# The mask of a cross-attention kernel spread ahead of the first projection, and one bank of scores moved behind four others

## The chip, the cores and the metric

The kernel runs on all eight cores of one Trainium2 chip. The cores share nothing while they run: each has one of the two batch rows and a quarter of its tokens. The metric is the device time of the slowest core, in microseconds (us), as the median of several runs. The profile is of one execution, read on its slowest core unless a core is named. TensorE is PE in the profile (its weight loads PEld), VectorE is DVE, ScalarE is ACT, GpSimd is POOL, SyncE is SP.

## The reference, cut to what matters

```
x = x + cross_attention(layernorm(x), ctx, mask)   # 16 query heads, 8 key/value heads of 128, 2048 context rows
x = x + state_space_block(layernorm(x))
x = x + mixture_of_experts(layernorm(x))

def cross_attention(t, c, mask):
    q, k, v = t @ Wq, c @ Wk, c @ Wv               # k and v serve two query heads each
    scores = where(mask, q @ k.T / sqrt(128), -inf)
    return nan_to_num(softmax(scores)) @ v @ Wo
```

Everything is float32, and x is 2 x 128 x 256. A core computes the window of tokens that its own 32 tokens depend on, 128 rows at most. Only the first lines of the attention are touched by the change: the layer norm of x, the projection of the first query heads, the mask as a penalty of 0 or -1e30 that is added to every score, and the scores of the first two heads.

## The kernel before, in words

Each engine has its own program, written out by hand in order, and engines wait for each other on semaphores. So an engine's order of instructions is its queue: what stands behind a waiting instruction waits too.

**Units.** A query head is a unit, n from 0 to 15, and two units share a key/value head i. The keys are never formed: the key weights are folded into the query, so that the scores of a unit are the product of the folded query with the context, transposed, 128 x 2048. These scores come in four banks of 512 columns, numbered (n, j) below. The score products run as three passes of rounded operands (high x high, high x low, low x high): PE line 457, 458 and 461. They need the high and low halves of the folded query (`qk_hi`, ACT line 874, and `qk_lo`, DVE line 1049) and of the context's bank (`ctxT_hi`, ACT line 879, and `ctxT_lo`, DVE line 1049). A bank is then scaled, masked and its row maxima taken in one DVE instruction (`mask_bank`, line 1058). When a unit has its four banks, ACT takes the exponentials, PE transposes them (`turn_probs`, line 473), and the sums over the context follow.

**The head.** SP issues the transfer of x, then the four banks of the transposed context, and more. ACT issues the first weights (`wqk`, 320 KB, line 882) and then the mask (2 KB, line 883). PE begins with 14 transposes of the identity that keep it busy (`keep_clock`, line 529, WARM_START), folds the first head's weights (`fold_weights(0)`, line 416), runs 4 more such transposes (WARM_FOLD), transposes the normalised x when DVE has it (line 640), folds the second head's weights (`fold_weights(1)`), and projects (`project_q(0)`, line 439: four matmuls for each of two heads, each head once its folded weights are copied back, by ACT at line 891 for the first and by DVE at line 1096 for the second). DVE normalises x as soon as it has come, and turns the mask into the 16 x 128 tile `bias16` only behind the copy of line 1096.

**The mask.** `bias16` holds the penalties of 16 groups of 128 columns in 16 rows. `spread_mask(j)` (line 428) makes a bank of 512 columns of it with four matmuls of 16 rows, each with one column of the identity spread over 128 columns as an operand, so that every token's row gets the same penalty. `take_pen` (ACT, line 888) or a copy on DVE (line 1108) brings the bank to `pen` in bf16, where all 16 units read it. The four banks use two PSUM banks in turn (`pen_bank`), so banks 2 and 3 wait until 0 and 1 are copied. Banks 0 and 1 are spread behind `project_q(0)`; bank 2 behind the scores of (0,1), bank 3 behind (0,2).

**The first two units.** PE's order behind the first two mask banks is (0,0), (1,0), (0,1), mask 2, (0,2), mask 3, (0,3), `project_q(1)`, (1,1), `fold_k(1)` (line 446), (1,2), (1,3), and then the transposes of unit 0. Bank (1,0) goes to a PSUM bank of its own, `tr_ps[:, 0]`, so it need not wait until (0,0) is masked. DVE makes the low halves of the four context banks, and then masks the banks (0,0) to (0,3).

Of the kernel before, what the change touches and what calls it, by code (L numbers as in the profile page):

```python
# [5 lines left out]
ALU = mybir.AluOpType  # L6
# [53 lines left out]
WARM_START, WARM_FOLD, WARM_OUT, WARM_SSM, WARM_TURN, WARM_MOE, WARM_PARTS, WARM_VAR, WARM_ACTS = 14, 4, 6, 17, 2, 11, 2, 2, 8  # L60


def cross_attention_ssm_moe(nc, x, live_row, ctx, ctx_t, mask, wqk, wvo, wv_t, win_t, small_by_row, small_by_head, wout_t, w1, w2, out):
    with ExitStack() as stack:
# [197 lines left out]
        def pen_bank(j):  # L262
            return (pv_ps[:], tr_ps[:, 1])[j % 2]
# [7 lines left out]
        def folded(h):  # L271
            return wqk_sb[:, 0, 0:KT * 2 * P].rearrange("p (k h d) -> p h k d", k=KT, h=2)[:, h]
# [133 lines left out]
        def _(pe):  # L406
# [13 lines left out]
            def spread_mask(j):  # L420

                if j == 0:
                    pe.wait_ge(pick_ok, 1)
                    pe.wait_ge(bias_ok, 1)
                if j >= 2:
                    pe.wait_ge(pen_ok[j - 2], 1)
                for s in range(4):
                    last = nc.tensor.matmul(pen_bank(j)[:, s * P:(s + 1) * P], pick16[:, 4 * j + s:4 * j + s + 1].broadcast_to([ST, P]), bias16[:],
                                            start=True, stop=True)
                last.then_inc(pen_ps, 1)  # L430
# [17 lines left out]
            def bank_scores(n, j):  # L448
                if j == 0 and n % 2 == 0:
                    pe.wait_ge(qkhi_ok, n // 2 + 1)  # L450
                if n == 0:
                    pe.wait_ge(ctxT_low, j + 1)
                if n > 0 and (n, j) != (1, 0):
                    pe.wait_ge(masked, 4 * (n - 1) + j + 1)
# [91 lines left out]
            def even_slot(n):  # L546
# [21 lines left out]
                if n == 0:  # L568
                    bank_scores(1, 0)
                bank_scores(n, 1)  # L570
                if n == 0:
                    spread_mask(2)
                turn_before(n, 0)
                turn_before(n, 1)
                bank_scores(n, 2)
                if n == 0:
                    spread_mask(3)
                bank_scores(n, 3)
# [58 lines left out]
            keep_clock(tr_ps[:, 1], WARM_FOLD)  # L637
# [4 lines left out]
            fold_weights(1)  # L642
            pe.wait_ge(xnT_ok, 1)
            project_q(0)
            for j in range(2):
                spread_mask(j)
# [182 lines left out]
        def _(act):  # L829
# [51 lines left out]

            act.dma_start(wqk_sb[:, 0], wqk[0]).then_inc(wqk_in[0], 16)
            act.dma_start(mask_u8[:], mask.rearrange("(c p) -> c p", p=P)).then_inc(mask_in, 16)
# [7 lines left out]
            nc.scalar.copy(folded(0), sc_ps[:, 0, 0:KT * P].rearrange("p (k d) -> p k d", k=KT)).then_inc(fold_ok[0], 1)  # L891
            act.wait_ge(xnT_ps, 1)
            nc.scalar.copy(xnT[:], tr_ps[:, 0, 0:KT * P].rearrange("p (k t) -> p k t", k=KT)).then_inc(xnT_ok, 1)
            high_ctxT(0)
            high_qk(0)
            high_ctxT(1)
            take_pen(0)
            high_ctxT(2)
            high_ctxT(3)
            take_pen(2)  # L900

            take_pen(3)
# [133 lines left out]
        def _(dve):  # L1036
# [14 lines left out]
            def mask_bank(n, j):  # L1051
# [3 lines left out]
                dve.wait_ge(scores, 4 * n + j + 1 + (n == 0 and j > 0))  # L1055
# [34 lines left out]
            nc.vector.tensor_copy(pick16[:], ident[0:ST, 0:ST]).then_inc(pick_ok, 1)  # L1090
            dve.wait_ge(x_in, 16)
            normalise(xn, x_sb, 1, slice(0, P))


            dve.wait_ge(fold_ps, 2)
            nc.vector.tensor_copy(folded(1), sc_ps[:, 1, 0:KT * P].rearrange("p (k d) -> p k d", k=KT)).then_inc(fold_ok[1], 1)

            dve.wait_ge(mask_in, 16)
            nc.vector.tensor_scalar(bias16[:], mask_u8[:], -1.0, -MASKED, ALU.add, ALU.mult).then_inc(bias_ok, 1)

            for j in range(NB):
                js = slice(j * BANK, (j + 1) * BANK)
                low_copy(ctxT_lo[:, js], ctxT_raw[:, js], ctxT_hi[:, js], ctxT_high, j + 1, ctxT_low)
                if j == 0:
                    low_qk(0)
                if j == 1:
                    dve.wait_ge(pen_ps, 2)
                    nc.vector.tensor_copy(pen[:, BANK:2 * BANK], pen_bank(1)).then_inc(pen_ok[1], 1)
            for n in range(NU):
# [20 lines left out]
                for j in range(NB):  # L1130
# [249 lines left out]
```

## Time and profile before

| | |
|---|---|
| median of 3 runs (lowest, highest) | 179.92 us (179.91, 180.47) |
| the profiled execution | 179.81 us |
| its span on the slowest core, core 6 | 178.1 us |
| spans of the eight cores | 177.1 to 178.1 us |
| PE busy on core 6 | 172.0 us (97%) |
| DVE, ACT, POOL busy | 118.0, 102.8, 53.6 us |

The time is the span of the slowest core and some 1.7 us around it. In the page's chain of work that ended last, followed back from the end, PE holds 92% of the span, so the kernel is one row of PE instructions with little between them. The rows further down are of that chain, of engines' instructions in order of time, and of transfers.

### The profile page before, as it was taken

Reading aid. Unit: us, or ns where it says so; the run is one execution under the profiler, and the core shown is the slowest. Engines: PE = TensorE matmul, PEld = TensorE weight load, DVE = VectorE, ACT = ScalarE, POOL = GpSimd, SP = SyncE. Lnnn points to the kernel's source line nnn. Section 1 sums busy time; section 2 is a strip of 40 time slices with the busy share of each in tenths; the row PEclk is TensorE's granted clock in tenths of the full one; section 3 lists DMA queues with packets and bytes.
Section 4 is the critical chain, followed back from the end, with each engine's and each line's share of the span. In section 5 each row is a group of like instructions: output and inputs, shape, how many; then the busy total and the mean of one; then the engine's idle time right before and its main releaser. Section 6 shows DMA issues by size and latency. Waiting matters only on the chain.

```text
span 178.1 us, 3215 instructions; the slowest of 8 cores (177.1 to 178.1 us)
## 1 busy us (share of the span) xinstructions
PE 172.0 (97%) x1196; PEld 147.0 (83%) x1196; DVE 118.0 (66%) x386; ACT 102.8 (58%) x180; POOL 53.6 (30%) x71
## 2 busy tenths in 40 slices
PE   5999999999999999999999999999999999999992
PEld 5967888979898988898898888988889898996550
DVE  1389995597587576948793868396867356674541
ACT  2266855756565847564847485658557730695630
POOL 2102999052006400830091019003700441141100
PEclk9999999999999999999999999999999999999999
DMA  5998799914000220041004000200020992000000
GB/s 133 196 265 236 266 329 303 307 73 147 0 2 4 52 95 0 2 115 36 0 0 139 12 0 2 77 0 0 2 74 4 315 276 118 4 0 0 4 0 7
DMA packets 5523, 15.99 MB, mean 90 GB/s; under 512 B 772, under 2 KB 1796, under 8 KB 5124
## 3 DMA queue, kind: packets, MB, share of 16 engines
q1 hardware_dynamic: 5332, 15.46, 29.0%
q10 hardware_dynamic: 176, 0.33, 0.5%
q8 instruction: 9, 0.15, 0.3%
q14 instruction: 6, 0.05, 0.1%
HBM read 15.76 MB, written 0.03 MB: 89 GB/s over the span
## 4 chain that ended last, share of the span: by engine, by line
PE 92%; DVE 4%; issue 1%; POOL 1%; ACT 0%; DVEq 0%; POOLq 0%
PE tr_ps L473 16%; PE pv_ps L486 15%; PE sc_ps L457 9%; PE sc_ps L461 8%; PE sc_ps L458 8%; PE pv_ps L492 7%; PE misc_ps L439 4%; PE tr_ps L529 3%; PE sc_ps L486 2%; PE misc_ps L446 2%; PE sc_ps L810 2%; PE sc_ps L696 2%; PE sc_ps L529 1%; PE misc_ps L409 1%; PE misc_ps L408 1%; PE misc_ps L410 1%
## 5 line engine op out<-in xcount | busy, mean ns | idle before, releaser
L834 ACT CAST pt<-tr_ps 128x512 fp32r<-128x512 f32 x64 | 36.7, 588 | 43.7 <-PE tr_ps L473 43.6
L1069 DVE TENSOR_TENSOR pt<-tr_ps,pt 128x512 fp32r<-128x512 f32 x64 | 43.4, 688 | 15.5 <-ACT pt L834 15.5
L1058 DVE CUSTOM_DVE_ANT_0 probs<-sc_ps,pen 128x512 f32<-128x512 f32 x63 | 42.5, 686 | 15.9 <-issue 15.9
L486 PE MATMUL pv_ps<-pt,ctx_hi 128*128 128x512 f32 x112 | 43.8, 417 | 0.0
L473 PE MATMUL tr_ps<-ident,probs 128*128 128x128 f32 x256 | 37.4, 273 | 0.1
L473 PEld LDWEIGHTS tr_ps<-ident,probs 128*128 128x128 f32 x256 | 30.6, 141 | 6.1 <-issue 1.0
L839 ACT ACTIVATE probs<-probs,nmax 128x2048 f32<-128x2048 f32 x16 | 32.2, 2010 | 1.9 <-DVE nmax L1063 1.4
L492 PE MATMUL pv_ps<-pt,ctx_lo 128*128 128x256 f32 x112 | 31.3, 280 | 0.0
L338 POOL TENSOR_TENSOR outT_lo<-outT,outT_hi 128x256 fp32r<-128x256 f32 x7 | 5.1, 730 | 77.6 <-ACT outT_hi L847 77.6
L457 PE MATMUL sc_ps<-ctxT_hi,qk_hi 128*128 128x512 f32 x63 | 28.3, 450 | 0.0
L461 PE MATMUL sc_ps<-ctxT_hi,qk_lo 128*128 128x512 f32 x63 | 24.8, 394 | 0.0
L458 PE MATMUL sc_ps<-ctxT_lo,qk_hi 128*128 128x512 f32 x63 | 24.8, 393 | 0.0
L486 PEld LDWEIGHTS pv_ps<-pt,ctx_hi 128*128 128x128 f32 x112 | 21.1, 188 | 3.8 <-issue 0.3
L492 PEld LDWEIGHTS pv_ps<-pt,ctx_lo 128*128 128x128 f32 x112 | 21.2, 190 | 0.5
L461 PEld LDWEIGHTS sc_ps<-ctxT_hi,qk_lo 128*128 128x128 f32 x63 | 11.8, 188 | 2.8
L457 PEld LDWEIGHTS sc_ps<-ctxT_hi,qk_hi 128*128 128x128 f32 x63 | 11.9, 189 | 1.5
L458 PEld LDWEIGHTS sc_ps<-ctxT_lo,qk_hi 128*128 128x128 f32 x63 | 12.0, 190 | 0.8
L345 POOL TENSOR_TENSOR yacc<-yacc,y_new 128x256 f32<-128x256 f32 x14 | 10.4, 743 | 4.8 <-ACT y_new L863 4.2
L334 POOL TENSOR_TENSOR wvo_lo<-wvo_sb,wvo_hi 128x640 fp32r<-128x640 f32 x7 | 11.0, 1568 | 0.5
L529 PE MATMUL tr_ps<-ident 128*128 128x128 f32 x49 | 8.3, 330 | 1.9 <-POOL ident L317 1.9
L529 PEld LDWEIGHTS tr_ps<-ident 128*128 128x128 f32 x49 | 7.2, 174 | 2.5 <-POOL ident L317 1.8
L332 POOL TENSOR_TENSOR wvo_hi<-wvo_sb,zero 128x640 fp32r<-128x640 f32 x7 | 8.8, 1256 | 0.4 <-DMA wvo_sb<-in_wvo 0.4
(235 smaller groups left out, 236.3 us busy)
## 6 DMA issues: line engine op xcount, KB each, us to landing
w_sb<-in_w SPq DMA_DIRECT2D x1, 3072.0 KB, 13.0
w_sb<-in_w SPq DMA_DIRECT2D x1, 2992.0 KB, 21.5
wvo_sb<-in_wvo SPq DMA_DIRECT2D x8, 320.0 KB, 3.6
wqk_sb<-in_wqk SPq DMA_DIRECT2D x7, 320.0 KB, 4.8
win<-in_win_t SPq DMA_DIRECT2D x1, 1288.0 KB, 12.5
ctxT_raw<-in_ctx_t SPq DMA_DIRECT2D x4, 256.0 KB, 7.1
wout<-in_wout_t SPq DMA_DIRECT2D x1, 512.0 KB, 8.4
wqk_sb<-in_wqk ACTq DMA_DIRECT2D x1, 320.0 KB, 3.6
```

The costliest lines, as they stand in the source:

```text
L334: pool.tensor_tensor(wvo_lo[:, i % 2], wvo_sb[:], wvo_hi[:, i % 2].bitcast(F32), ALU.subtract).then_inc(wvo_split, 1)
L457: nc.tensor.matmul(score_bank(n, j), qk_hi[:, buf, cols], ctxT_hi[:, js], start=True, stop=False)
L458: nc.tensor.matmul(score_bank(n, j), qk_hi[:, buf, cols], ctxT_lo[:, js], start=False, stop=False)
L461: nc.tensor.matmul(score_bank(n, j), qk_lo[:, buf, cols], ctxT_hi[:, js], start=False, stop=True).then_inc(scores, 1)
L473: last = nc.tensor.transpose(tr_ps[:, g % 2, s * P:(s + 1) * P], probs[:, m % 2, t * P:(t + 1) * P], ident[:])
L486: nc.tensor.matmul(pv_bank(s).rearrange("p (z h t) -> p z h t", z=2, h=2)[:, :, heads], ctx_hi[:, t], pt[s % 2][:, t].rearrange("p (z h t) ...
L492: last = nc.tensor.matmul(pv_bank(s)[:, 0:2 * P], ctx_lo[:, t], pt[s % 2][:, t, 0:2 * P], start=False, stop=(t == ST - 1))
L529: nc.tensor.transpose(bank[:, 0:P], ident[:], ident[:])
L834: nc.scalar.copy(pt[(m // 2) % 2][:, 4 * g:4 * g + 4, c:c + P], tr_ps[:, g % 2].rearrange("p (s t) -> p s t", s=4)).then_inc(turned_hi, 1)
L839: nc.scalar.activation(probs[:, n % 2], probs[:, n % 2], ACT.Exp, bias=nmax[:, n % 2:n % 2 + 1], scale=1.0, accum_out=zsum[:, n:n + 1]).th ...
L1058: nc.vector.tensor_tensor_reduce(probs[:, n % 2, js], score_bank(n, j), pen[:, js], SCALE, -3e38, ALU.add, ALU.max, mx[:, n % 2, j:j + 1]) ...
L1069: nc.vector.tensor_tensor(buf[:, t4, 2 * P + c:3 * P + c], tr_ps[:, g % 2].rearrange("p (s t) -> p s t", s=4), buf[:, t4, c:c + P].bitcast ...
```

## The change

PE: the 4 transposes of WARM_FOLD go, and mask banks 0 and 1 are spread in their place. Banks 2 and 3 are spread behind `fold_weights(1)`, ahead of `project_q(0)`. For that `pen_bank` gives the four banks four PSUM banks, those of 2 and 3 being the score banks of (0,2) and (0,3); the wait for earlier copies goes, and (0,2) and (0,3) wait until their mask bank is copied out. The scores come in the order (0,0), (0,1), (0,2), (0,3), (1,0).

ACT: the mask's transfer is issued ahead of that of the weights. The copies of mask banks 0, 2 and 3 stand further ahead: bank 0 before the copy of the transposed x, bank 2 before `high_qk(0)`, bank 3 between the high halves of context banks 2 and 3.

DVE: `bias16` is made ahead of the layer norm, behind a wait for the mask; mask bank 1 is copied between the layer norm and the copy of the second folded weights; (0,0) is masked ahead of the low half of context bank 3 rather than behind it.

```diff
-WARM_START, WARM_FOLD, WARM_OUT, ... = 14, 4, 6, ...
+WARM_START, WARM_OUT, ... = 14, 6, ...
...
         def pen_bank(j):
-            return (pv_ps[:], tr_ps[:, 1])[j % 2]
+            return (pv_ps[:], tr_ps[:, 1], sc_ps[:, 2], sc_ps[:, 3])[j]
...
             def spread_mask(j):
-                if j >= 2:
-                    pe.wait_ge(pen_ok[j - 2], 1)
...
             def bank_scores(n, j):
                 if n == 0:
                     pe.wait_ge(ctxT_low, j + 1)
+                    if j >= 2:
+                        pe.wait_ge(pen_ok[j], 1)
...
                 bank_scores(n, 0)
-                if n == 0:
-                    bank_scores(1, 0)
                 bank_scores(n, 1)
-                if n == 0:
-                    spread_mask(2)
                 turn_before(n, 0)
                 turn_before(n, 1)
                 bank_scores(n, 2)
+                bank_scores(n, 3)
                 if n == 0:
-                    spread_mask(3)
-                bank_scores(n, 3)
+                    bank_scores(1, 0)
...
             fold_weights(0)
-            keep_clock(tr_ps[:, 1], WARM_FOLD)
+            for j in range(2):
+                spread_mask(j)
             pe.wait_ge(xn_ok, 1)
...
             fold_weights(1)
+            for j in range(2, NB):
+                spread_mask(j)
             pe.wait_ge(xnT_ok, 1)
             project_q(0)
-            for j in range(2):
-                spread_mask(j)
...
+            act.dma_start(mask_u8[:], mask.rearrange("(c p) -> c p", p=P)).then_inc(mask_in, 16)
             act.dma_start(wqk_sb[:, 0], wqk[0]).then_inc(wqk_in[0], 16)
-            act.dma_start(mask_u8[:], mask.rearrange("(c p) -> c p", p=P)).then_inc(mask_in, 16)
...
             nc.scalar.copy(folded(0), ...).then_inc(fold_ok[0], 1)
+            take_pen(0)
             act.wait_ge(xnT_ps, 1)
             nc.scalar.copy(xnT[:], ...).then_inc(xnT_ok, 1)
             high_ctxT(0)
+            take_pen(2)
             high_qk(0)
             high_ctxT(1)
-            take_pen(0)
             high_ctxT(2)
+            take_pen(3)
             high_ctxT(3)
-            take_pen(2)
-
-            take_pen(3)
...
-                dve.wait_ge(scores, 4 * n + j + 1 + (n == 0 and j > 0))
+                dve.wait_ge(scores, 4 * n + j + 1)
...
+            dve.wait_ge(mask_in, 16)
+            nc.vector.tensor_scalar(bias16[:], mask_u8[:], -1.0, -MASKED, ALU.add, ALU.mult).then_inc(bias_ok, 1)
             dve.wait_ge(x_in, 16)
             normalise(xn, x_sb, 1, slice(0, P))
+            dve.wait_ge(pen_ps, 2)
+            nc.vector.tensor_copy(pen[:, BANK:2 * BANK], pen_bank(1)).then_inc(pen_ok[1], 1)
             dve.wait_ge(fold_ps, 2)
             nc.vector.tensor_copy(folded(1), ...).then_inc(fold_ok[1], 1)
-            dve.wait_ge(mask_in, 16)
-            nc.vector.tensor_scalar(bias16[:], mask_u8[:], ...).then_inc(bias_ok, 1)
             for j in range(NB):
                 low_copy(ctxT_lo[:, js], ...)
                 if j == 0:
                     low_qk(0)
-                if j == 1:
-                    dve.wait_ge(pen_ps, 2)
-                    nc.vector.tensor_copy(pen[:, BANK:2 * BANK], pen_bank(1)).then_inc(pen_ok[1], 1)
+                if j == NB - 2:
+                    mask_bank(0, 0)
...
-                for j in range(NB):
+                for j in range(1 if n == 0 else 0, NB):
```

## Rows read from the trace of the kernel before

**Rows 1.** Spans and mean granted clock, cores 2 and 6.
```profile
core 2: 177.1 us, clock 0.996
core 6: 178.1 us, clock 1.000
```

**Rows 2.** Busy time in one stretch, core 6: length, then PE and the other engines.
```profile
15.47:146.80 131.33, 131.24 (x835) 115.36 (x834) 93.83 (x294) 83.34 (x139) 46.68 (x48) 1.00 0.29 93
```

**Rows 3.** Chain that ended last, core 6: start us, us, engine and line.
```profile
5.10 0.85 PE sc_ps L416 x4
5.95 0.85 PE tr_ps L529 x4
...
7.23 0.86 PE sc_ps L416 x4
...
8.12 0.44 DVE wqk_sb L1096
...
8.60 0.71 PE misc_ps L439 x4
9.31 0.32 PE pv_ps L428 x4
...
9.86 0.43 PE sc_ps L457
...
12.15 0.32 PE pv_ps L428 x4
12.47 0.43 PE sc_ps L457
12.90 0.23 PE sc_ps L458
...
13.36 0.33 PE tr_ps L428 x4
...
14.58 0.89 PE misc_ps L439 x8
...
18.12 0.87 PE tr_ps L473 x8
```

**Rows 4.** Instructions in order of time, core 2, PE: start us, us, then the instruction.
```profile
4.89 0.63 PE L416 MATMUL sc_ps<-wqk_sb 128*128 128x128 f32 x4
...
8.84 0.50 PE L457 MATMUL sc_ps<-ctxT_hi,qk_hi 128*128 128x512 f32 x1
```

**Rows 5.** Instructions in order of time, core 6, PE, ACT and DVE.
```profile
5.59 0.41 DVE L1045 TENSOR_SCALAR xn<-x_sb,mv,rstd 128x256 f32<-128x256 f32 x1 [0.68 <-POOL rstd L323]
...
9.24 0.39 PE L428 MATMUL pv_ps<-bias,pick 16*128 16x128 bf16 x4
9.35 0.37 ACT L874 CAST qk_hi<-misc_ps 128x256 fp32r<-128x256 f32 x1 [1.19 <-PE misc_ps L439]
9.48 0.38 PE L428 MATMUL tr_ps<-bias,pick 16*128 16x128 bf16 x4
9.62 0.62 ACT L879 CAST ctxT_hi<-ctxT_raw 128x512 fp32r<-128x512 f32 x1
...
10.27 0.69 DVE L1049 TENSOR_TENSOR ctxT_lo<-ctxT_raw,ctxT_hi 128x512 fp32r<-128x512 f32 x1
...
12.69 0.68 DVE L1058 CUSTOM_DVE_ANT_0 probs<-sc_ps,pen 128x512 f32<-128x512 f32 x1
...
13.31 0.68 DVE L1058 CUSTOM_DVE_ANT_0 probs<-sc_ps,pen 128x512 f32<-128x512 f32 x1
```

**Rows 6.** DMA issues, core 6: size, us from issue (0.79, 0.79, 1.22) to landing.
```profile
wqk_sb<-in_wqk ACTq DMA_DIRECT2D x1, 320.0 KB, 3.6
x_sb<-in_x SPq DMA_DIRECT2D x1, 128.0 KB, 3.3
mask_u<-in_mask ACTq DMA_DIRECT2D x1, 2.0 KB, 4.5
```

**Rows 7.** The same view, core 1.
```profile
wqk_sb<-in_wqk ACTq DMA_DIRECT2D x1, 320.0 KB, 4.1
```

More of the change, by code:

```diff
@@ L58 @@
 EPS = 1e-5
-WARM_START, WARM_FOLD, WARM_OUT, WARM_SSM, WARM_TURN, WARM_MOE, WARM_PARTS, WARM_VAR, WARM_ACTS = 14, 4, 6, 17, 2, 11, 2, 2, 8
+WARM_START, WARM_OUT, WARM_SSM, WARM_TURN, WARM_MOE, WARM_PARTS, WARM_VAR, WARM_ACTS = 14, 6, 17, 2, 11, 2, 2, 8
 def cross_attention_ssm_moe(nc, x, live_row, ctx, ctx_t, mask, wqk, wvo, wv_t, win_t, small_by_row, small_by_head, wout_t, w1, w2, out):
@@ L1090, in _ @@
             nc.vector.tensor_copy(pick16[:], ident[0:ST, 0:ST]).then_inc(pick_ok, 1)
+            dve.wait_ge(mask_in, 16)
+            nc.vector.tensor_scalar(bias16[:], mask_u8[:], -1.0, -MASKED, ALU.add, ALU.mult).then_inc(bias_ok, 1)
             dve.wait_ge(x_in, 16)
             normalise(xn, x_sb, 1, slice(0, P))
+            dve.wait_ge(pen_ps, 2)
+            nc.vector.tensor_copy(pen[:, BANK:2 * BANK], pen_bank(1)).then_inc(pen_ok[1], 1)
             dve.wait_ge(fold_ps, 2)
             nc.vector.tensor_copy(folded(1), sc_ps[:, 1, 0:KT * P].rearrange("p (k d) -> p k d", k=KT)).then_inc(fold_ok[1], 1)
-            dve.wait_ge(mask_in, 16)
-            nc.vector.tensor_scalar(bias16[:], mask_u8[:], -1.0, -MASKED, ALU.add, ALU.mult).then_inc(bias_ok, 1)
             for j in range(NB):
```

## The prediction, made before the changed kernel was run

> **What bounds the kernel now.** I read the spans of the cores first. They differ by 1.0 us, and core 6 is the longest [rows 1]; the reader is to keep that for the head. Then the busy time by stretch: from 15.47 us to 146.80 us PE is busy 131.24 of 131.33 us [rows 2], so there nothing but PE's own work counts, and the change leaves that work alone. What it can win or lose lies before 15.47, when `project_q(1)` ends. So I read the chain from the first fold on [rows 3]. It is PE nearly all the way, with one step of DVE at 8.12. Two things stand out. Matmuls in the fold take 0.85 us for four, and four transposes take 0.85 too; in core 2 four matmuls of the fold are over within 0.63 us, pipeline included [rows 4]. So core 6 still ran at half the pace, as 1.2 GHz is of 2.4, up to the last fold (7.23, 0.86 us) and not after it (eight of `project_q` in 0.89). Both cores' granted clock reads about 1 as a mean [rows 1], so that column doesn't show it; the durations do. Second, core 6 begins its first scores at 9.79 to 9.86 and core 2 at 8.84 [rows 3, 4]: 0.95 us apart, and the spans are 1.0 us apart. A us in the head is a us of the time. I call the end of `project_q(0)` on core 6 T; before, T = 9.31.
>
> **The change part by part.**
>
> *Mask banks 0 and 1 for WARM_FOLD.* Removed: 0.85 us on core 6 [rows 3]. Added: eight matmuls of 16 rows. Between scores a block of four costs 0.32 us, and the first matmul behind it takes 0.43 instead of 0.23 (12.15, 12.47, 12.90) [rows 3]: 0.52. A second block next to it adds 0.24 (9.24 to 9.48) [rows 5]. So the pair costs 0.76 at full pace, of which 0.48 is matmuls. At half pace the trace has none; if the matmuls double, 1.24. Lower end: 0.48, nothing paid for changing over; upper: everything doubled, 1.52. I take 1.24, as everything else on core 6 at that time runs at half pace: +0.39. So xn's transposes begin at 5.95 + 1.24 = 7.19 and take 0.43, then comes the fold; the pace changes at about 8.0 whatever is running, so the fold's last part runs fast: 7.62 to 8.00 slow, the remaining 0.48 of slow work in 0.24. The fold ends at 8.24 instead of 8.09: +0.15.
>
> *Mask banks 2 and 3 behind the second fold.* Before, PE did half of `project_q(0)` there and then waited for DVE's copy (8.12, 0.44) to start the other half at 8.60 [rows 3]. Now the pair of blocks covers that copy, but costs more than the cover is worth: 8.24 + 0.76 = 9.00, then eight matmuls without a wait, 0.89 as at 14.58: T = 9.89, that is +0.58. With 0.48 and no change-over, and the fold's end as before, T = 9.46; with 1.52 in the first block and 1.0 in the second, T = 10.3.
>
> *What banks 0 and 1 leave behind T.* Before, they cost nothing: they ran at 9.31 to 9.86, while ACT made `qk_hi` (9.35, 0.37) [rows 3, 5]. That gap of 0.55 stays, empty now.
>
> *The scores.* Two mask blocks leave the row of banks: 2 x 0.52 = 1.04 us. But (1,0), which needs no context bank beyond the first, no longer stands behind (0,0), and the low halves now pace PE. From T, with durations of [rows 3, 5]: `ctxT_hi(1)` starts as before at T + 0.31, so `ctxT_lo(1)` at T + 0.96 (10.27), done at T + 1.65. (0,0) ends at 0.55 + 0.89 = T + 1.44, so (0,1) waits until T + 1.72 and ends at 2.61, (0,2) at 3.31. DVE's instructions of this size follow 0.62 apart (12.69, 13.31): second low half at T + 1.58, the moved mask of (0,0) at 2.20, the last low half at 2.82, done at T + 3.51. (0,3) waits for it: 3.57 + 0.89 = 4.46. (1,0) ends at 5.15, `project_q(1)` at T + 6.04. Before it was 15.47 - 9.31 = 6.16. So of the 1.04 us only 0.12 stays: two waits (0.28 and 0.26) with a slow first matmul behind each (0.20 and 0.20) take most of it. `ctxT_hi(3)`, behind `take_pen(3)`, comes in time for DVE.
>
> *Sum.* +0.58 - 0.12 = +0.46 at the end of `project_q(1)`. What follows keeps its order. Unit 0 has its maxima earlier, but its transposes at 18.12 stand behind the last scores of unit 1 in PE's order [rows 3], so the earlier exponentials give nothing. 179.81 + 0.46 = 180.27; that execution is 0.11 under the median of 179.92. I say 180.3.
>
> *The added waits.* DVE's wait for the mask holds back the layer norm, POOL's reciprocal root and PE's transposes. It costs nothing if `bias16` (one small instruction) is done before x lands at 0.79 + 3.3 = 4.09 [rows 6]. ACT's copy of mask bank 0 stands ahead of the copy of xnT, but PE spreads bank 0 before it transposes xn, so it is over first. Mask bank 2's copy stands ahead of `qk_hi`; ACT was idle 1.19 us there [rows 5], which hides it. DVE's copy of bank 1 stands ahead of the second folded copy, in an idle stretch before 8.12. The waits for the copies of mask banks 2 and 3 are met before the low halves are. On ACT's queue the weights go out 0.43 us later: on core 6 they come at 4.82 instead of 4.39, still ahead of PE's 5.10; on core 1 at 5.32 instead of 4.89 [rows 6, 7], so PE idles 0.2 there. That core reached its scores earlier than core 6 (its span is shorter), so it doesn't set the time. SP waits for T ahead of the third head's weights, which nothing needs soon. POOL's queue loses nothing.
>
> *A rule against the trace.* Core 2 has fast folds at 4.89 behind 14 transposes and nothing else [rows 4]. The Trainium skill, TensorE: Matmul & The Clock Gate, Part 4, says that transposes on PE don't count as busy in the way that raises the clock. By that rule the mask's real matmuls in place of four transposes would end core 6's slow pace sooner, and up to half of the 1.2 us from 6.8 to 8.0 would come back, 0.6, and leave the time unchanged. The trace disagrees on core 2, so I give it 0.03, within the second rival below.
>
> **The rivals.**
>
> *The row of scores closes up: faster.* If (0,1) and (0,3) didn't wait, the sum from T would be 0.55 + 0.89 + 4 x 0.70 + 0.89 = 5.13 instead of 6.16. With T + 0.58 that is -0.45: 179.4. For it: the two mask blocks do go. Against it: (0,1) needs the second low half, whose high half stands behind `qk_hi` on ACT as before. Chance 0.11.
>
> *Head and row cancel: no change.* If changing over costs nothing on PE in the head (T = 9.46), the sum is +0.15 - 0.12, 179.8. For it: in the head there is less in flight before a block. Against it: [rows 3] show the change-over at both places between scores. Chance 0.20.
>
> *The mask is late: slower.* It took 4.5 us from its issue, behind 320 KB [rows 6]. If it took as long in front, `bias16` would be done at about 5.5, the layer norm would start 1.4 us later, and xn, over at 6.00 before [rows 5], would come at 7.4. PE would want it at 7.19, so T would be 0.3 later: 180.6; on a core that reached full pace early, PE would wait longer, but it has a us in hand. It decides from a landing at about 5.0 on. For it: 2 KB in many small rows. Against it: x, with 128 KB, took 3.3, and the mask no longer has anything ahead of it. The Trainium skill, DMA: Bandwidth & Descriptors, Anatomy of one DMA, gives a fixed cost of about 2.0 us; an estimate from it is a landing at 2.8, no cost. No run so far shows a small transfer with an empty queue. Chance 0.10.
>
> *PE comes to full pace later: slower.* The weights come 0.43 us later, and a core whose PE idles at 5.1, or whose 16-row matmuls keep PE less busy, may keep half pace longer. Core 6 against core 2, about 3 us of slow pace more, is 0.95 us of start [rows 3, 4]. One more such step on the slowest core is 180.3 + 0.95 = 181.2. Against it: on core 6 itself the weights come in time. Chance 0.14.
>
> **How the numbers follow.** Forecast 180.3 with a chance of 0.45. Its own range, from the ends of the two blocks (T = 9.46 to 10.3, so 179.8 to 180.7), I widen below to the faster rival's edge and above to the late pace: 179.5 to 181.0. A change under 0.3% (0.54 us) can't be told from none, so same is 179.38 to 180.46. Of the forecast's 0.45, 0.28 falls there and 0.17 above; the cancelling case is same (0.20); the faster rival is 0.11; the two slower ones give 0.23 above, 0.01 of it below the bound. Faster 0.11, same 0.49, slower 0.40.
>
> **What would show it.** In the changed profile: `project_q(0)` ending some 0.6 us later than before on a core at half pace; PE idle before (0,0), before (0,1), each ended by ACT or DVE, and before (0,3); the end of `project_q(1)` about 0.5 us later; the same length from there to the end. Wrong, if (0,1) follows (0,0) without a wait, if a mask block in the head takes under 0.3 us in all, or if bn_stats waits for the mask rather than x.

## The result, and the profile after

The changed kernel takes 192.09 us (median of four runs, 191.26 to 192.31) against 180.19 for the kernel before in the same series: a ratio of 1.065, 95% interval 1.060 to 1.070. The forecast was 180.3, at most 181.0. So the change costs 12 us where the forecast had 0.4. One of the four runs before (202.75) and one of the changed kernel's (192.31) were in a slower state that some executions show, and the ratio is taken from the others. The profiled execution took 192.06 us.

The spans come first. Before, the cores lay 1.0 us apart [rows 1]; now they lie 9.5 us apart (core, span, mean granted clock):

```profile
core 0: 190.3 us, clock 1.000
core 1: 180.8 us, clock 0.978
core 2: 188.0 us, clock 0.955
```

A loss that differs so much from core to core isn't a longer list of work, which is the same on all. The chain that ended last on core 0 (start us, us, engine and line) tells where to look:

```profile
1.23 6.85 DMA wqk_sb<-in_wqk
...
8.12 1.22 PE sc_ps L416 x4
9.35 0.54 PE pv_ps L426 x4
9.88 0.43 PE tr_ps L426 x4
...
12.74 2.02 PE misc_ps L437 x8
...
15.71 1.21 DVE ctxT_lo L1046
...
18.03 1.84 DVE ctxT_lo L1046
...
21.50 1.69 DVE ctxT_lo L1046
...
26.16 1.63 PE misc_ps L437 x8
...
30.39 0.87 PE tr_ps L473 x8
```

Its ends answer to [rows 3]. The first fold starts at 8.12 instead of 5.10, `project_q(0)` ends at 14.76 instead of 9.31, `project_q(1)` at 27.79 instead of 15.47, and unit 0's transposes start at 30.39 instead of 18.12: 12.27 us later. The whole loss is made before 28 us, and the row behind it is the old one. Three things are in this chain that the one before had not: a transfer at its head, PE's instructions at twice their time (eight matmuls of the projection in 2.02 us, against 0.89), and three of DVE's four low halves at 2.6 to 4.2 times theirs (the chain has only a part of each).

*The transfer.* The issues of core 0 (tile, queue, KB, us from issue to landing), beside [rows 6, 7]:

```profile
wqk_sb<-in_wqk ACTq DMA_DIRECT2D x1, 320.0 KB, 6.9
x_sb<-in_x SPq DMA_DIRECT2D x1, 128.0 KB, 2.1
mask_u<-in_mask ACTq DMA_DIRECT2D x1, 2.0 KB, 2.0
```

The mask, in front, takes 2.0 us and is not late. The weights, issued 0.43 us later than before, don't land 0.43 us later: they take 5.3 to 6.9 us over the cores instead of 3.0 to 4.1. PE's waits up to 28 us (what waited for what, total us, times, longest):

```profile
PE sc_ps L457 <- DVE ctxT_lo L1046: 3.1, 3, 1.3
PE sc_ps L416 <- DMA wqk_sb<-in_wqk: 3.0, 1, 3.0
```

*The pace.* Core 2's stretches (us; PE, PEld, DVE, ACT, POOL busy; granted clock; DMA share; GB/s) show the clock at half, the 1.2 GHz level instead of 2.4, until 26 us, although PE is busy most of that time:

```profile
2.00:8.00 6.00, 3.30 (x15) 2.90 (x16) 1.35 (x5) 0.99 (x1) 0.82 (x2) 1.00 0.91 213
8.00:9.00 1.00, 1.00 (x10) 0.88 (x10) 0.00 (x0) 0.37 (x1) 0.00 (x0) 0.70 0.88 279
9.00:20.00 11.00, 9.50 (x36) 6.55 (x33) 7.26 (x10) 4.48 (x9) 5.00 (x2) 0.50 0.68 203
20.00:26.00 6.00, 5.31 (x18) 4.53 (x19) 3.41 (x14) 2.09 (x2) 5.78 (x6) 0.54 0.79 258
26.00:30.00 4.00, 4.00 (x23) 3.40 (x23) 3.67 (x15) 1.93 (x4) 2.86 (x5) 1.00 1.02 308
```

On core 0 this column reads 1.00 throughout while its instructions take twice as long, so the durations are what to read. Core 2's opening transposes, which take the same time in both kernels, and its first fold (idle time before each in brackets):

```profile
1.86 3.25 PE L529 MATMUL tr_ps<-ident 128*128 128x128 f32 x14 [1.86 <-POOL ident L317]
7.81 0.71 PE L416 MATMUL sc_ps<-wqk_sb 128*128 128x128 f32 x4 [2.70 <-DMA wqk_sb<-in_wqk]
```

Fourteen transposes in 3.25 us are 0.93 for four, while four take 0.60 where PE is at full pace: so PE starts at half pace, though the column reads 1.00 there too. On core 0 and four others the first fold behind the wait takes 1.22, and half pace is kept. On cores 1, 2 and 6 it takes 0.71, and the pace falls 0.6 to 2.6 us later.

*The low halves.* `ctxT_lo` on core 0 (minimum, median, maximum in ns), then POOL beside it (start us, us):

```profile
L1046 DVE TENSOR_TENSOR ctxT_lo<-ctxT_raw,ctxT_hi x4: 682/2080/2847, 12.2 to 21.4; 128x512 fp32r<-128x512 f32 x4
```
```profile
15.67 1.90 POOL L351 TENSOR_TENSOR ctx_hi<-ctx_raw,zero 128x1024 fp32r<-128x1024 f32 x1 [10.97 <-DMA ctx_raw<-in_ctx]
17.64 2.69 POOL L353 TENSOR_TENSOR ctx_lo<-ctx_raw,ctx_hi 128x1024 fp32r<-128x1024 f32 x1
```

The first low half, at 12.2, takes 0.68 us. The other three begin behind 15.67, when POOL has begun to split the context, and take 1.8 to 2.85 us. On core 1, the fastest, POOL begins at 15.14, when the last low half is over at 14.8, and each takes 0.68 to 0.69. The Trainium skill, SBUF — State Buffer, section SBUF: two separate sides, says that an instruction of DVE with two operands in SBUF and one of GpSimd that reads SBUF shut each other out for the whole length of one. The trace agrees: 0.68 alone, and beside POOL up to 2.85, of which 0.68 leaves 2.17, within POOL's own 1.9 to 2.7.

My theory at this point: the later issue lets the context's 1 MB onto the 16 DMA engines ahead of the weights; the wait for them, of 1.5 to 3 us, keeps PE at half pace or brings it back there; the delay brings the low halves beside POOL's split, and the waits for them hold PE at half pace. The rivals: the new order of work itself costs it; the 16-row mask matmuls hold PE at half pace without any wait; or the two go together.

### The profile page after: what moved, and what is told of

Same layout as the page of the kernel before. It is cut to its first block, busy times and chain, and to the rows that moved or that the text cites. A ratio compares the mean times of both kernels' runs of the same rounds, so it can differ in the third digit from the quotient of the medians.

```text
span 190.3 us, 3209 instructions; the slowest of 8 cores (180.8 to 190.3 us)
## 1 busy us (share of the span) xinstructions
PE 177.8 (93%) x1192; PEld 150.2 (79%) x1192; DVE 123.2 (65%) x386; ACT 103.0 (54%) x180; POOL 54.6 (29%) x71
## 4 chain that ended last, share of the span: by engine, by line
PE 85%; DVE 6%; DMA 4%; issue 2%; ACT 1%; POOL 0%; ACTq 0%; DVEq 0%
PE tr_ps L473 15%; PE pv_ps L486 14%; PE sc_ps L457 8%; PE sc_ps L461 7%; PE sc_ps L458 7%; PE pv_ps L492 7%; PE misc_ps L437 5%; DMA wqk_sb<-in_wqk 4%; DVE ctxT_lo L1046 2%; PE sc_ps L486 2%; PE misc_ps L444 2%; PE sc_ps L807 2%; PE sc_ps L693 1%; PE sc_ps L529 1%; PE misc_ps L409 1%
## 5 line engine op out<-in xcount | busy, mean ns | idle before, releaser
L457 PE MATMUL sc_ps<-ctxT_hi,qk_hi 128*128 128x512 f32 x63 | 29.6, 471 | 3.5 <-DVE ctxT_lo L1046 3.1
L461 PE MATMUL sc_ps<-ctxT_hi,qk_lo 128*128 128x512 f32 x63 | 25.8, 409 | 0.0
L458 PE MATMUL sc_ps<-ctxT_lo,qk_hi 128*128 128x512 f32 x63 | 25.7, 408 | 0.0
L457 PEld LDWEIGHTS sc_ps<-ctxT_hi,qk_hi 128*128 128x128 f32 x63 | 12.4, 196 | 7.2 <-DVE ctxT_lo L1046 5.2
L461 PEld LDWEIGHTS sc_ps<-ctxT_hi,qk_lo 128*128 128x128 f32 x63 | 12.4, 197 | 2.9
L458 PEld LDWEIGHTS sc_ps<-ctxT_lo,qk_hi 128*128 128x128 f32 x63 | 12.6, 200 | 0.8
L437 PE MATMUL misc_ps<-xnT,wqk_sb 128*128 128x128 f32 x64 | 10.2, 312 | 0.0
L437 PEld LDWEIGHTS misc_ps<-xnT,wqk_sb 128*128 128x128 f32 x64 | 9.7, 226 | 0.7 <-issue 0.2
L529 PE MATMUL tr_ps<-ident 128*128 128x128 f32 x45 | 7.2, 322 | 1.9 <-POOL ident L317 1.9
```

The source lines that it names most:

```text
L437: last = nc.tensor.matmul(misc_ps[:, h * P:(h + 1) * P], wqk_sb[:, p % 2, k * 2 * P + h * P:k * 2 * P + (h + 1) * P], xnT[:, k], start=(k ...
L457: nc.tensor.matmul(score_bank(n, j), qk_hi[:, buf, cols], ctxT_hi[:, js], start=True, stop=False)
L458: nc.tensor.matmul(score_bank(n, j), qk_hi[:, buf, cols], ctxT_lo[:, js], start=False, stop=False)
L461: nc.tensor.matmul(score_bank(n, j), qk_lo[:, buf, cols], ctxT_hi[:, js], start=False, stop=True).then_inc(scores, 1)
```

## The experiments

On the chip of e1 to e4 cores 6 and 7 ran every kernel, that of before too, at a granted clock of 0.92 to 0.97, so these four are read on cores 0 to 5, where the slowest takes 178.3 us before the change (median of seven runs), and 189.9 and 190.4 in two series of the changed kernel on other chips.

### The order of two transfers alone (e2), and the changed kernel without it (e1, e6)

e2 is the kernel before with one line moved; e1 is the changed kernel with the mask on SP's queue ahead of x; e6 is the changed kernel with SP holding back the context until x has come.

```diff
 # e2, ACT of the kernel before
+act.dma_start(mask_u8[:], ...)
 act.dma_start(wqk_sb[:, 0], wqk[0])...
-act.dma_start(mask_u8[:], ...)
 # e1
+sp.dma_start(mask_u8[:], ...)
 sp.dma_start(x_sb[:], x)
-act.dma_start(mask_u8[:], ...)
 # e6, ahead of the transfers of the context
+sp.wait_ge(x_in, 16)
```

> The kernel before, with one part of the change alone: ACT issues the mask ahead of the weights. Theory A: the weights land 5 to 7 us after their issue, PE waits 1.5 to 3 us for them, falls to half pace, and the time is 187 to 192. Rival B: the order of the work is that of before, so only the 0.43 us of the later issue shows, 180 to 181.

> The changed kernel, but the mask's transfer goes out on SP ahead of x, so that the first weights are ACT's first transfer again (as in the kernel before); the mask still comes early. Theory A (the weights, issued 0.43 us later behind the mask, land 2 to 3 us later because the context's four banks get in among them; everything else follows from PE's idle time): the weights land about 3.6 us after issue again instead of 5.3 to 6.9, PE has no wait for them, and the time is what the first sum gave, 180.3, give or take 0.5. Rival B (the order of mask banks and scores itself makes it slow: the low halves collide with POOL, PE idles and loses its pace): the time stays above 187 although the weights are in time.

> The changed kernel, but SP holds back the context's four banks until x has landed (about 2.9 us instead of 1.23). Theory A: with only x ahead of them the weights, still issued at 1.23, land 3 to 3.6 us after issue, and PE waits for them no more than 0.2 us; the time gains from that and loses by the context's later banks. Rival (a transfer behind a small one on ACT's queue is late whatever else runs): the weights still take 5.3 us or more.

e2: the slowest of cores 0 to 5 takes 183.7 us, 5.4 more than before, from one swapped pair of lines and no other change. That is the direction expected, but less than the 7 to 12 of the expectation, and less than half of what the whole change costs. Its pace is back by 12 to 17 us, and low halves meet POOL's split on four of the six cores (the longest of each 2.4 to 2.85 us). Issues of its core 0:

```profile
wqk_sb<-in_wqk ACTq DMA_DIRECT2D x1, 320.0 KB, 7.0
mask_u<-in_mask ACTq DMA_DIRECT2D x1, 2.0 KB, 2.1
```

e1: the weights land in 3.2 to 3.5 us on cores 0 to 5, and the slowest of these takes 180.4. So nearly ten of the twelve us are gone with the order of issue, and 2.1 remain. They lie on the cores that stay at half pace: 0, 2 and 4 until about 14 us (180.2 to 180.3), and core 1 behind a wait of 1.36 us for a bank of the context (180.1); cores 3 and 5 with neither take 178.7. e6: the weights land 2.9 to 4.7 us after their issue, behind the mask as in the change, where 3 to 3.6 was expected: 183.94 us over two runs, ratio 1.021 (1.015 to 1.027). So most of the delay comes from the context beside the weights and not from the mask in front of them. PE still waits 0.3 to 0.9 us for them on four cores; what the 3.8 us that remain are made of (this wait, the 16 rows, the context that comes later by design) was not taken apart. The chip moved less in that time, too; core 0 from 2 to 4 us (stretch, length, granted clock, DMA share, GB/s), first before, then changed:

```profile
2.00:3.00 1.00, 1.00 0.84 261
3.00:4.00 1.00, 1.00 1.53 264
```
```profile
2.00:3.00 1.00, 1.00 0.59 145
3.00:4.00 1.00, 1.00 1.04 177
```

Why these engines move 145 to 177 GB/s instead of 261 to 264 in that order no run settles. The Trainium skill, DMA: Bandwidth & Descriptors, section Queues, rings and completion order, says that an engine takes packets from the queues that have work in turn. The trace agrees in direction: x, with only the mask's 2 KB beside it until the weights are issued at 1.23, takes 2.1 to 2.6 us in the changed kernel, and 2.7 to 3.8 before, with the weights beside it from the start.

### What the half pace costs, and the collision (e4, e3)

Both leave the weights late. e4 lengthens the transposes that PE runs while it waits; e3 lets POOL split the context only when DVE has its four low halves.

```diff
 # e4
-WARM_START, WARM_OUT, ... = 14, 6, ...
+WARM_START, WARM_OUT, ... = 32, 6, ...
 # e3, POOL, ahead of the split of the context
+pool.wait_ge(ctxT_low, NB)
```

> The changed kernel with 32 transposes of the identity at the start instead of 14, so that PE is busy until about 7 to 8.5 us, near the landing of the weights. Theory D (the idle PE falls to half pace, and that is most of the loss): full pace from about 8 us on, T (the end of project_q(0)) near 11.6, the low halves done before POOL starts at 15.1 to 15.7, the end of project_q(1) near 17.6 and the time 182 to 183. If the loss is the late weights and the collision rather than the pace: 188 or more.

> The changed kernel, but POOL begins to split the context (its 2 us instructions) only once DVE has made all four low halves of the transposed context. Theory C (the low halves take 2 to 2.8 us instead of 0.68 because POOL runs at the same time, and PE waits for them): the low halves take 0.68 us each again, PE's three waits for them (3.1 us) and what the half pace adds go, 187 to 189. If the collision is only a side effect of PE's half pace and costs nothing by itself: 191 to 192 as before.

e4: on cores 0 to 5 the slowest takes 180.5 us (median of five runs, 180.4 to 183.5; the sixth, with a granted clock of 0.85 on cores 0 to 3, took 201.3). PE on core 0 in order of time (start us, us):

```profile
3.61 4.66 PE L529 MATMUL tr_ps<-ident 128*128 128x128 f32 x24
8.11 0.61 PE L416 MATMUL sc_ps<-wqk_sb 128*128 128x128 f32 x4
8.65 0.39 PE L426 MATMUL pv_ps<-bias,pick 16*128 16x128 bf16 x4
...
10.56 1.16 PE L437 MATMUL misc_ps<-xnT,wqk_sb 128*128 128x128 f32 x8
```

The first fold starts at 8.11, the same us as in the changed kernel (8.12), the work behind it is the same, 16 rows and all, and it runs at full pace: 0.61 for four instead of 1.22, 1.16 for eight instead of 2.08. So three us of lateness, with PE busy through them, cost 2.2 us. e3: the slowest of cores 0 to 5 takes 183.8, and the low halves have their old time while PE is still at half pace early (DVE's low halves, then PE's first score matmul at its old time, core 0):

```profile
L1047 DVE TENSOR_TENSOR ctxT_lo<-ctxT_raw,ctxT_hi x4: 683/685/693, 11.8 to 17.3; 128x512 fp32r<-128x512 f32 x4
```
```profile
17.35 0.40 PE L458 MATMUL sc_ps<-ctxT_hi,qk_hi 128*128 128x512 f32 x1
```

The matmul of the scores at 16.29 still takes 0.63, so the pace rises at about 17 us, against some 27 on core 0 of the changed kernel: the waits for slow low halves do hold it down.

So the loss on the slowest of cores 0 to 5, from 178.3, takes steps: 180.5 with late weights and a busy PE, 183.8 with late weights and an idle one, and some 190 with the collision on top: +2.2, +3.3, and some +6, where the last step compares two chips. The collision is the largest single term, and it is made by the lateness: in the runs with nothing late in the head (e1 above, e5, e16 and e17 below) every low half on every core takes 0.67 to 0.69 us. (The 2.2 hold the new order of work too, 0.7 by e16.) The terms don't simply add. The order of the transfers alone costs 5.4 (e2), and the rest of the change without it 0.7 (e16) to 2.1 (e1); together they cost some 12, so that some 4.5 to 6 us of the loss are made only where both meet.

### Is it the 16 rows? (e5, e7, and the changed kernel again)

The mask's matmuls use 16 of PE's 128 rows. Here zeros fill `bias16` to 128 rows: in e1 (e5) and in the changed kernel (e7), which runs again beside them.

```diff
-bias16 = sbuf_in(staging)("bias16", [ST, P], BF16)
-pick16 = sbuf_in(staging)("pick16", [ST, ST], BF16)
+bias16 = sbuf_in(staging)("bias16", [P, P], BF16)   # zero but for 16 rows
+pick16 = sbuf_in(staging)("pick16", [P, ST], BF16)
```

> The run with the mask's transfer on SP and the weights first, with one more edit: the mask's matmuls span 128 rows instead of 16 (the tile of penalties is padded with rows of zeros, the picking columns with zeros), so they give the same banks in the same number of instructions. Theory E (in that run PE was busy without a break and still kept half pace to 14.4 us on half of the cores, because matmuls of 16 rows don't bring PE to full pace): with 128 rows the pace rises by 8 to 9 us on every core, no core is longer than 1 us over the kernel before, and the slowest undisturbed core falls from 180.4 to about 178.8. Rival (it is the short blocks and the change-overs, or chance, not the rows): the same two groups of cores, 178 and 180.3.

> The changed kernel with the same edit alone: mask matmuls of 128 rows, the weights still late. Theory E: the wait for the weights stays 1.5 to 3 us, but PE comes to full pace 3 to 5 us earlier than in the changed kernel, and fewer low halves meet POOL: the slowest undisturbed core falls from 190 to 184 to 186. If PE's idle time alone keeps the pace low: 188 to 190 as before.

> The changed kernel itself, so that the others of this chip have it beside them: 191 to 192, slowest core 189 to 190, the weights 5.3 to 6.9 us after issue.

The changed kernel again: 192.14 us, ratio 1.067. e7: 188.42, ratio 1.048 (1.043 to 1.054), so 3.7 us of its loss hang on the rows; e5: 181.62, ratio 1.008 (1.006 to 1.011). e1 shows most plainly that few rows can go with half pace while PE is busy. PE on its core 0 has no gap from 1.85 to 11.3 us and one of 0.46 behind it, and yet:

```profile
8.32 1.03 PE L427 MATMUL sc_ps<-bias,pick 16*128 16x128 bf16 x8
9.28 2.08 PE L438 MATMUL misc_ps<-xnT,wqk_sb 128*128 128x128 f32 x8
...
13.69 0.63 PE L459 MATMUL sc_ps<-ctxT_lo,qk_hi 128*128 128x512 f32 x1
...
14.75 0.39 PE L459 MATMUL sc_ps<-ctxT_lo,qk_hi 128*128 128x512 f32 x1
```

Cores 2 and 4 go the same way; on the other five the second fold is at full pace, 0.61 for four. In e5 it is 0.61 on six cores and 0.73 and 0.92 on the two in which the pace changes during it. But e4 has the 16 rows at full pace, so by themselves they don't bring the pace down; they are one way of not raising it. (Nor are they needed: e2 has none of them in its head, and there core 1 runs its first fold in 0.71 and the projection behind it in 2.03.) e5 also shows what a wait does to a core that had reached full pace. Core 7, its slowest (179.9 us):

```profile
9.54 0.39 PE L462 MATMUL sc_ps<-ctxT_hi,qk_lo 128*128 128x512 f32 x1
11.81 0.50 PE L458 MATMUL sc_ps<-ctxT_hi,qk_hi 128*128 128x512 f32 x1 [1.88 <-DVE ctxT_lo L1046]
...
12.63 0.64 PE L458 MATMUL sc_ps<-ctxT_hi,qk_hi 128*128 128x512 f32 x1
...
16.08 0.41 PE L462 MATMUL tr_ps<-ctxT_hi,qk_lo 128*128 128x512 f32 x1
```

It idles 1.88 us for a bank of the context. (The context is issued 0.46 us later here, behind the mask on SP; that this is why the bank is late was not tested.) Three score matmuls behind the wait still run at full pace, and the eight from 12.63 on take 0.60 to 0.66 each instead of 0.40: they need until 16.08, 3.45 us, where eight that follow 0.23 apart need 1.8. So the wait cost nearly twice its length.

### The same loss by another transfer (e8, e9, e11)

If an idle PE is what counts, any late transfer should do it. In e8 the mask goes out on GpSimd's queue, with 128 rows; e9 has 16 rows; e11 is e8 with the scores in their old order.

```diff
 # e8, on the kernel of e7
-act.dma_start(mask_u8[:], ...)
+pool.dma_start(mask_u8[:], ...)
```

> The changed kernel with the mask's transfer on GpSimd's queue, behind the making of the identity, so that it stands ahead of no other transfer; ACT's first is the weights, SP's first is x, as before. The mask's matmuls have 128 rows. What is left of the change is then the order of the work on PE, ACT and DVE. Theory F (of the 1.5 us that the run with the mask on SP and 128 rows still lost, most was context banks landing late, up to 1.9 us of waiting on one core, because everything on SP went out 0.45 us later): no wait for a context bank over 0.6 us, the time is what the first sum gave, +0.46 us, a ratio of 1.000 to 1.005. Rival (the new order itself is worth 1 us or more of loss): 1.006 to 1.010.

> The same with the mask's matmuls of 16 rows, as the change has them. Theory E (16 rows keep PE from full pace): some cores hold half pace to 12 to 15 us, as with the mask on SP, and the slowest core is 1 to 2 us longer than with 128 rows, a ratio of 1.008 to 1.015. Rival (the rows don't matter): the same as the run with 128 rows.

> The run with the mask on GpSimd's queue and 128 rows, with (1,0) back behind (0,0) as in the kernel before. By the sum of the prediction (1,0) then fills the wait ahead of (0,1), (0,1) ends at T + 2.84, (0,2) at 3.54, (0,3) at 4.27, and project_q(1) at T + 5.2 instead of T + 6.04: 0.8 us less than that run, 0.4 us less than the kernel before, a ratio near 0.998. Rival (the low halves pace the row of banks whatever stands in between): the same as that run.

The expectation missed where it held the mask to be early. It took 6.4 to 7.0 us from its issue there, while the weights came in time (core 0):

```profile
wqk_sb<-in_wqk ACTq DMA_DIRECT2D x1, 320.0 KB, 4.2
mask_u<-in_mask POOLq DMA_DIRECT2D x1, 2.0 KB, 7.0
```
```profile
PE sc_ps L458 <- DVE ctxT_lo L1046: 3.7, 3, 1.6
PE pv_ps L427 <- DVE bias L1091: 3.5, 1, 3.5
```

The loss is that of the changed kernel: 192.43 us, ratio 1.063 (1.059 to 1.067), with 3.5 us of PE idle in the head and 3.7 behind low halves that run beside POOL. So the weights need not be late: a late mask makes a loss of the same kind. (Not of the same size: with 128 rows late weights gave 188.42 in e7, on another chip.) e9: 193.37 (1.073); e11: 191.29 (1.059), where an early mask would have made it near 0.998.

### Weights and x on each other's queues (e12, e13, e14)

```diff
 # e12, on the kernel of e7
-sp.dma_start(x_sb[:], x)
+sp.dma_start(wqk_sb[:, 0], wqk[0])...
-act.dma_start(mask_u8[:], ...)
-act.dma_start(wqk_sb[:, 0], wqk[0])...
+act.dma_start(x_sb[:], x)
+act.dma_start(mask_u8[:], ...)
```

> The changed kernel with 128-row mask matmuls and other queues: SP's first transfer is the weights, with the context's banks behind them on the same queue; ACT's first is x, with the mask behind it. So the weights go out at 0.79 as before, and the mask lands near x. If the prediction's sum for the order of the work holds: PE has no wait for a transfer, T is about 0.6 us later than in the kernel before, and the time is +0.3 to +0.7 us, a ratio of 1.002 to 1.004. If the new order itself loses more, or a transfer is late all the same: 1.008 or more.

> The same with (1,0) back behind (0,0). By the prediction's durations project_q(1) ends at T + 5.2 instead of T + 6.04: 0.8 us less than the run before it, so 0.2 to 0.5 us less than the kernel before, a ratio near 0.998. If the low halves pace the banks all the same: no difference to the run before it.

> The first of these with 16-row mask matmuls. Theory E: PE keeps half pace to 12 to 15 us on part of the cores although it is never idle, and the slowest core is 1 to 2 us longer than with 128 rows, a ratio of 1.010 to 1.015. Rival: the same as with 128 rows.

This was meant as a version with nothing late, and isn't one: the mask, second on its queue, took 4.0 to 6.2 us, and PE waited for it on many cores. e12: 185.15 us, 1.028 (1.023 to 1.032). e13, with (1,0) back behind (0,0): 184.42, 1.023 (1.019 to 1.027). e14, with 16 rows: four runs from 185.10 to 191.03, too far apart to be set against e12, with matmuls of `project_q(0)` at half pace on all cores, also on those that waited only 0.2 to 0.4 us for the mask (and 1.0 to 1.1 for the normalised x). What the 16 rows cost here is not shown. Two of e12's cores, 0 and 6, waited 0 and 0.4 us for the mask, ran `project_q(0)` at full pace and took 178.5 and 178.8.

### An earlier start (e10, e15)

If the pace is what counts in the head, PE could begin before the identity is there, on ones that DVE sets (the kernel before otherwise; 18 matmuls in place of 14 transposes in e10, 9 in e15).

```diff
-keep_clock(tr_ps[:, 1], WARM_START)
+pe.wait_ge(ones_ok, 1)
+for n in range(18):                                  # e15: 9
+    nc.tensor.matmul(tr_ps[:, 1, 0:P], ones[:], ones[:], start=True, stop=True)
```

> The kernel before, but PE begins with 18 matmuls on a tile that DVE sets at once, instead of 14 transposes that wait for the identity until 1.85 us. Theory G (how late a core comes to full pace sets the slowest core, and the earlier PE is busy the earlier it rises): PE is busy from about 1.1 us, the latest core rises 0.7 us earlier, and the time falls by 0.2 to 0.4 us, a ratio of 0.998 to 0.999. Rival (the weights' landing at 4.4 to 4.9 us and the rise at its own times set the start): 1.000.

> The kernel before, with PE beginning at 1.1 us instead of 1.85 on nine matmuls of float32, which PE runs as eighteen passes, so that they end at about 4.95 us like the transposes before. Theory G: the latest core comes to full pace 0.7 us earlier, the time falls by 0.2 to 0.4 us, a ratio of 0.998 to 0.999. Rival: the start is set by the weights' landing and the pace rises when it did, 1.000.

e10: 181.75, ratio 1.007 (1.004 to 1.010). Each of these matmuls ran as two instructions of PE, 36 in 7.11 us on core 2, until 8.22: longer than what they replace. e15: 180.38, ratio 1.001 (0.998 to 1.003). Both expectations of a gain fell. The kernel before loses next to nothing to the pace in its head.

### The rest of the change, with the transfers of before (e16, e17)

This is the test of the prediction's sum: the transfers as before, the four warming transposes back, and all four banks (128 rows) behind the second fold. e17 takes the order of the scores back as well.

```diff
 # e16, PE
 fold_weights(0)
+keep_clock(tr_ps[:, 1], 4)
-for j in range(2): spread_mask(j)
 ...
 fold_weights(1)
-for j in range(2, NB): spread_mask(j)
+for j in range(NB): spread_mask(j)
 # ACT: weights first, then the mask; take_pen(0) behind the copy of xnT
 # DVE: bias16 behind the layer norm, the copy of bank 1 behind that of the second fold
 # e17, PE
 bank_scores(n, 0)
+if n == 0: bank_scores(1, 0)
 ...
 bank_scores(n, 3)
-if n == 0: bank_scores(1, 0)
```

> The changed kernel with the head's transfers as before (weights, then mask on ACT's queue), so the four mask banks are spread only behind the second fold, with 128 rows instead of 16; the four warming transposes are back. What is left of the change is that all banks are ahead of project_q(0) and that (1,0) stands behind (0,3). Theory (the 12 us come from the weights' late landing and the half pace behind it, the order itself costs under a us): weights land 3 to 4.1 us after their issue, PE does not wait for them, full pace from 8 us. Four blocks cost 4 x 0.24 + 0.28 = 1.24, so on a core like core 6 project_q(0) starts at 8.1 + 1.24 = 9.3 and project_q(1) 6.14 later (as measured where no transfer was late) at 15.5, against 14.58 before: +0.9, 180.9. Rival (spreading the banks ahead of the projection is itself what brings PE to half pace): 185 or more, with matmuls of the projection at 1.6 to 2.1 us for eight.

> The same with (1,0) back behind (0,0). Theory: 5.45 us from project_q(0) to project_q(1), as measured where no transfer was late, so 14.8 against 14.58: +0.2, 180.2, no difference from before that can be told; 0.7 us faster than the run beside it. Rival (half pace from the spreading): 185 or more, and hardly a difference between the two runs.

e16: 182.04 us against 181.04 on that chip, ratio 1.005 (1.003 to 1.007); e17: 181.71, 1.004 (1.002 to 1.007). Neither is near 185, so the rival (the spreading itself slows PE) falls. From about 18 us on that chip grants some cores only 0.81 of the clock for a while: 6 and 7 in every run, of before too, 2 and 3 in two of 15 runs before, five of five of e16 and nine of eleven of e17 (why more often there stays open). So the head is read on cores 0, 1, 4 and 5, which don't have it (but for one run of e17 that is left out). Their mean is 177.65 us before, 178.31 in e16 (+0.66) and 177.53 in e17 (-0.12). The theory had +0.9 and +0.2: 0.2 to 0.3 too much each, and the difference between them, 0.78, against 0.7. The chain of e16 on core 6:

```profile
8.63 0.96 PE misc_ps L437 x8
9.61 0.37 ACT qk_hi L870
...
10.54 0.70 DVE ctxT_lo L1045
...
11.29 0.50 PE sc_ps L457
...
12.45 0.62 DVE ctxT_lo L1045
...
13.11 0.50 PE sc_ps L457
...
14.77 0.89 PE misc_ps L437 x8
```

No kernel here beats the one before; e15 can't be told from it, nor e17 on those four cores.

## Why the prediction was wrong, point by point

**The step that failed is the last of "The added waits": the weights' landing.** It took 0.43 us of later issue as 0.43 us of later landing (4.82 on core 6, 5.32 on core 1, PE idle 0.2). Measured: landings 1.6 to 4.2 us later, core by core, on core 0 at 8.08, and PE idle 1.5 to 3.0. e2 has it from the moved line alone, and e6 and e1 take it away. [Rows 6] could have warned: x, issued at the same time on the other queue, took 3.3 us for 128 KB and the mask 4.5 for 2 KB, so landing times there did not go by size alone. The context's 1 MB, issued between 1.2 and 3 us on SP, stood in no step of the sum.

**The price of the rival that came true failed with it.** "PE comes to full pace later" had the mechanism (weights later, PE idle at 5.1, half pace kept) and a chance of 0.14, but took its price from core 6 against core 2, 0.95 us [rows 3, 4]. That is a difference between cores that both were busy. The measured price: half pace for some 18 us instead of until 8, and a second cost behind it, the low halves beside POOL, that no step and no rival named. Before, POOL began at 16.5 on core 6, with the low halves over by 12.8, a margin of 3.7 us that I didn't read.

**"The pace changes at about 8.0 whatever is running" failed.** It was read off one core and used for the first mask pair. Before, the pace had already risen by 4.89 on core 2, 5.92 on core 1 (four transposes in 0.60) and 7.00 on core 0 (the fold in 0.61). In e1 it rose at 14.5 on core 0, with PE never idle before 11.3. In e4, where transposes filled the wait, PE ran fast from its first fold on. The latter agrees with core 2 before [rows 4] against the rule on transposes that the prediction weighed.

**The mask banks in the head** were priced at 1.24 us for the first pair at half pace: 0.97 on core 0 of the changed kernel (0.54 and 0.43 in the chain), between the lower end and the value taken. Four banks at full pace took 1.05 in e16 (8.63 less 7.58, with 128 rows).

**The row of scores held.** From T, the end of `project_q(0)`, the prediction had the second low half over at T + 1.65, the last at T + 3.51, (1,0) over at T + 5.15 and `project_q(1)` at T + 6.04, with waits before (0,1) and (0,3). In e16 on core 6 T is 9.59, and these come at 11.24, 13.07, 14.77 and 15.66: T + 1.65, 3.48, 5.18 and 6.07. In the old order the moved bank would have hidden both waits; e17 against e16 gives 0.78 us for it. e16's +0.66 lies near the forecast of +0.46, but in part by luck: e16 has 128 rows, the four warming transposes, and its first pair of banks behind the second fold, and on core 6 T moved by 0.28 there and not by the 0.58 of the sum. The change as written, with only the mask moved to SP, lost 2.1 us (e1), and with 128 rows some 1.4 (e5, on cores 0 to 5).

**The late mask** wasn't late: 2.0 us from issue to landing in the changed kernel. The fixed cost that the prediction took from the Trainium skill, DMA: Bandwidth & Descriptors, Anatomy of one DMA, is given there for transfers that GpSimd issues, and the mask was on ACT's queue. The trace agrees in size on ACT's queue (1.9 to 2.4 us over the cores), which by that page is luck, and not on GpSimd's own, where the same 2 KB took 6.4 to 7.0 (e8). The *row closes up* and *head and row cancel* can't be seen in the changed kernel; e16 shows both waits of the row, so the first is refuted, and a mean of +0.66 speaks against the second.

## What to carry to other kernels

Before a small transfer is put ahead of a large one, list what the other queue issues in the next us or two: the large one then shares the engines with all of it, and its landing can move by many times the shift of its issue. Price an idle PE in the head by what it does to the pace of the next ten us, not by its length, and fill a wait that can't be avoided with transposes. And for each engine that will run late, look up what else will be running beside it by then.

## What the runs showed of the hardware that was not expected

- After a wait of 1.9 us in the middle of dense work PE ran three score matmuls at full pace and the next eight at half (e5, core 7). On core 1 of the changed kernel the pace even falls 2.6 us after the wait is over: folds at 0.61 for four from 8.05, then `project_q(0)` in 2.08 from 9.13.
- Matmuls of 16 rows in place of 128 went with half pace to 14.5 us (e1, core 0), with PE not idle before 11.3, though 128-row work ran between them; with 128 rows the pace was full by about 8 us on all eight cores (e5).
- The same 2 KB took 2.0 us first on ACT's queue, 4.0 to 6.2 second on it, and 6.4 to 7.0 on GpSimd's (the changed kernel, e12, e8).
- DVE's subtraction with two operands in SBUF takes 0.68 us alone and 1.8 to 2.85 beside POOL's split of the context.
